# Attention kernel with per-domain queries: the on-chip copies of x in three batches an iteration instead of two

**Profiler page.** How to read it: one execution, slowest core, us unless ns; L and a number is a source line. 1 busy time by engine, 2 the same in 40 slices (tenths; PEclk the granted TensorE clock), 3 DMA queues, 4 the chain that set the end, 5 groups by cost and what they waited for, 6 DMA issues and landing times.

```text
span 8811.4 us, 330146 instructions
## 1 busy us (share of the span) xinstructions
PE 7720.8 (88%) x114183; PEld 6534.0 (74%) x114183; DVE 6290.0 (71%) x10883; ACT 6266.3 (71%) x12559; POOL 5757.1 (65%) x6421
## 2 busy tenths in 40 slices
PE   5888888889888889888988888988898888898886
PEld 4777777777777777777777777777777777777775
DVE  5577777777777777777777777777777777777776
ACT  2677777777777777777777777777777777777774
POOL 1466666666666666666666666666666666666666
PEclk8999999999999999999999999999999999999997
DMA  2455555555555555555555555555555555555553
GB/s 47 107 141 134 138 135 138 133 139 137 136 135 140 136 137 135 138 134 137 137 138 134 141 134 138 136 138 134 139 137 136 134 142 132 136 137 137 133 127 100
DMA packets 1965495, 1166.69 MB, mean 132 GB/s; under 512 B 1585936, under 2 KB 1839512, under 8 KB 1965459
## 3 DMA queue, kind: packets, MB, share of 16 engines
q1 hardware_dynamic: 1857747, 742.36, 37.4%
q0 software_dynamic: 107712, 423.86, 15.6%
HBM read 220.91 MB, written 216.28 MB: 50 GB/s over the span
## 4 chain that ended last, share of the span: by engine, by line
PE 54%; DMA 19%; SPq 9%; issue 7%; ACT 4%; POOL 4%; ACTq 2%; DVE 1%; POOLq 0%; DVEq 0%
DMA xsw<-xt 19%; PE ps_s L816 12%; PE ps_t L828 9%; PE ps_v L837 8%; PE ps_y L797 8%; SPq L288 7%; PE ps_y L854 7%; PE ps_pt L787 5%; PE ps_xt L773 3%; ACT xt L652 3%; SPq L290 2%; PE ps_bk L846 2%; POOL o_sb L381 1%; POOL n_sb L377 1%; ACTq L652 1%
## 5 line engine op out<-in xcount | busy, mean ns | idle before, releaser
L394 POOL TENSOR_TENSOR e_sb<-e_sb,sm 100x500 f32<-100x500 f32 x1650 | 1899.9, 1151 | 2155.6 <-DVE sm L590 2155.5
L816 PE MATMUL ps_s<-xbd,t_sb 128*100 128x100 f32 x16500 | 1902.9, 264 | 798.3 <-DMA xsw<-xt 786.3
L816 PEld LDWEIGHTS ps_s<-xbd,t_sb 128*100 128x100 f32 x16500 | 1627.5, 172 | 905.5 <-issue 831.5
L709 ACT ACTIVATE t_sb<-ps_t 128x500 f32<-128x500 f32 x1650 | 969.4, 587 | 1694.5 <-PE ps_t L828 1694.4
L602 DVE TENSOR_REDUCE mx<-ps_s 100x10 f32<-100x500 f32 x1650 | 1115.5, 676 | 921.1 <-PE ps_s L816 919.1
L587 DVE TENSOR_REDUCE sm<-e_sb 100x10 f32<-100x500 f32 x1650 | 1106.7, 671 | 677.6 <-ACT e_sb L725 633.1
L720 ACT ACTIVATE vbd<-ps_v 50x320 f32<-50x320 f32 x3300 | 1419.9, 430 | 92.2 <-PE ps_v L837 72.0
L837 PEld LDWEIGHTS ps_v<-wv,xbd 64*50 64x50 f32 x33000 | 1253.8, 130 | 267.1 <-issue 52.5
L797 PE MATMUL ps_y<-pt_sb,vbd 114*64 114x50 f32 x33000 | 1308.3, 226 | 0.0
L837 PE MATMUL ps_v<-wv,xbd 64*50 64x64 f32 x33000 | 1287.7, 225 | 0.0
L797 PEld LDWEIGHTS ps_y<-pt_sb,vbd 114*64 114x64 f32 x33000 | 1099.5, 138 | 217.2 <-issue 15.2
(11 more groups left out here) (109 smaller groups left out, 10004.3 us busy)
## 6 DMA issues: line engine op xcount, KB each, us to landing
yst<-yt SPq DMA_DIRECT2D x330, 625.0 KB, 4.0
xbd<-xt SPq DMA_DIRECT2D x660, 187.5 KB, 5.4
xsw<-xt SPq DMA_DIRECT2D x660, 187.5 KB, 5.5
a_sb<-a_tab SPq DMA_DIRECT2D x1650, 64.0 KB, 2.8
xbd<-xt SPq DMA_DIRECT2D x660, 125.0 KB
xsw<-xt SPq DMA_DIRECT2D x660, 125.0 KB
xin<-in_x,x_idx POOLq DMA_INDIRECT x660, 3.9
out_y<-o_sb,o_idx POOLq DMA_INDIRECT x660
```

The lines of the kernel that those rows point to most:

```text
L394: nc.gpsimd.tensor_tensor(v, v, r, ALU.mult).then_inc(S["e_norm"], 1)
L816: last = nc.tensor.matmul(ps_s[0:TOK, q * TOK:(q + 1) * TOK], t_sb[:, BUF3[b], q, :, :].rearrange("p r i -> p (r i)"), xbd[:, b, q, :, :]. ...
```

**Old kernel.**

| | us |
|---|---|
| median of three runs | 8797.77 |
| profiled execution | 8813.26 |
| its span | 8811.4 |
| TensorE matmuls busy | 7720.8 (88%) |
| VectorE, ScalarE, GpSimd busy | 6290.0, 6266.3, 5757.1 (71%, 71%, 65%) |
| mean granted clock of TensorE | 0.951 |

**Reference program.**

```python
keys   = einsum('bfe,eo->bfo', inputs, W_key)
values = einsum('bfe,eo->bfo', inputs, W_Value)
querys = einsum('bfe,beo->bfo', inputs, W_Query_domains[idx])      # a matrix per domain
scores = einsum('bihd,bjhd->bhij', q, k) / sqrt(HD)                # H = 2 heads, HD = 32
out = einsum('bhij,bjhd->bihd', softmax(scores), v).reshape(b, f, e)
out = relu(out + einsum('bfe,eo->bfo', inputs, W_Res))
out = (out - mean) * rsqrt(var + EPS) * ln_scale[idx] + ln_bias[idx]   # over the 64 numbers
```

**Patch.**

`X_LOADS` becomes three batches: chunks 0 and 1, chunks 2 and 3, chunk 4. Each batch waits for V of its own last chunk of the iteration before: chunk 1, chunk 3 and chunk 4 (before: chunk 2 and chunk 4). In SP's queue the first stays behind the query matrix of chunk 1, the second comes behind that of chunk 3 and ahead of `yst`, the third stays at the end. The bytes are the same; there are 12 DMAs of x an iteration instead of 8. Three semaphores `xb_in` take the place of two, so ScalarE's copy into `xt` (line 652) names three in its wait, in an instruction that it had before.

```diff
-X_LOADS = [(0, 3), (3, 5)]
-X_LOAD_OF = [0, 0, 0, 1, 1]
+X_LOADS = [(0, 2), (2, 4), (4, 5)]
+X_LOAD_OF = [0, 0, 1, 1, 2]
...
                         sp.wait_ge(S["xt_ev"], t // ITS * (ITS * 3))
                         sp.sem_inc(S["sp_go"], 1)
-                        ge(sp, S["v_mm"], (t - 5) * U - 2)
+                        ge(sp, S["v_mm"], (t - 5) * U - 3)
                         load_x(t, 0)
+                    if "front" in on and u == 3:
+                        ge(sp, S["v_mm"], (t - 5) * U - 1)
+                        load_x(t, 1)
                     if u == 3 and "bk" in on:
                         j = t - 11
...
                     if "front" in on and u == 4:
                         ge(sp, S["v_mm"], (t - 5) * U)
-                        load_x(t, 1)
+                        load_x(t, 2)
```

**Predicted.** TensorE was taken as bound by late x loads and the half clock behind them. Clean work 7455, block starts 112, new waits 172 and clock 43 made 7782 against 8540, so 8040 us forecast, range 7880 to 8300.

**Effect.** Change in run time: -8.4%.

| | before | after |
|---|---|---|
| median, us | 8799.43 (4 runs, 8794.0 to 8802.44) | 8060.26 (4 runs, 8058.88 to 8060.61) |
| profiled execution, us | 8813.26 | 8058.88 |
| mean granted clock of TensorE | 0.951 | 0.980 |

The ratio is 0.916, with a 95% interval of 0.9144 to 0.9176: 739 us less, against 758 forecast.

What follows compares the result with a forecast made beforehand.

Steps and rivals of the forecast that it cites:

- The ordinary stall: TensorE's wait for x before S of chunk 4 in ordinary iterations: 2.0 us, to go altogether.
- the gather of x: GpSimd's DMA traffic from slot 3, taken to cause much of the first batch's lateness: 8.5 us needed, 6.6 available.
- The rival that size hardly counts: Batch landing takes its time whatever the size; block starts keep 4.0 us of stall: 8190 us, chance 4%.
- Block starts: S's wait for x at 66 block starts falls from 4.0 to 1.7 us, 112 us in all.
- Next limit: Without the stall, VectorE's scaling and GpSimd's layer norm run late in slot 0: 264 x 0.65 = 172 us.
- PT waits 0.5 to 0.8 us: In ordinary iterations, PT would wait this long for GpSimd's norm, delayed by VectorE's late maximum.
- Clock: TensorE's half clock counted behind block starts alone, 0.38 us for each us of stall: 43 us.
- yst: Load now behind batch 1 in SP's queue: 4.8 us of delay covered, no cost; rival that it comes late, 4%.
- new waits: The sum's term for PT waiting on the norm in ordinary iterations: 172 us; a rival without it, 7870 us, 10%.

Runs made afterwards that it cites:

- size_only_b: Changed kernel with its smaller first batch (chunks 0 and 1) held to the old release, V of chunk 2: 8094.75 us, ratio 0.918.
- xout2_early: Changed kernel with ScalarE's last copy into xt moved ahead of its other copies in slot 4: 7959.16 us, ratio 0.903.
- later_scale2: later_scale with GpSimd's two output DMA issues also moved from slot 1 to slot 2, behind the norm there: 7910.26 us, ratio 0.898.
- small_nsb: Changed kernel with VectorE's scaling of n_sb for the second sample working on one of ten fields: 7918.79 us, ratio 0.900.
- later_scale: Changed kernel with VectorE's second-sample scaling behind slot 0's maximum and subtraction, GpSimd's second-sample bias and index copy behind slot 1's norm: 8144.19 us, ratio 0.924.
- small_affine: Changed kernel with GpSimd's layer-norm scale and bias for the second sample working on one of ten fields: 7901.08 us, ratio 0.896.

**Why the prediction was right, and where it missed.**

**The ordinary stall: right, but for half of the reason.** It went altogether, and S waits for x at block starts alone. The prediction argued from the release 5.65 us earlier. The run with the old release shows that most of the stall goes without it: the smaller batch alone leaves 0.42 us of 2.0. (The release alone cannot be run, as a batch with chunk 2 in it has to wait for V of chunk 2.) The prediction had the number for it, 4.4 us for a batch of two chunks, and did not ask what it gives at the old release (4.4 of the 6.6 us that the load had: no stall, or, in traffic, a small one).

The prediction put much of the lateness down to the gather of x, and no run moved the gather on purpose. The traces agree with it: from the first issue to S, in us, medians over the whole trace,

| | 4 x 187.5 KB (before) | 4 x 125 KB |
|---|---|---|
| ordinary iterations, gather issued 1.9 to 2.7 us ahead of the batch | 8.64 | 6.74 (size_only_b) |
| block starts, gather issued 5.5 us ahead | 6.83 | 5.04 (changed kernel) |

So the size is worth 1.8 to 1.9 us in either kind of iteration, and the kind 1.7 to 1.8 us at either size. The ten block starts of xout2_early where the gather comes late, at 6.7 us against 5.0, fit the same picture.

**The rival that size hardly counts** fell at this size: 2.0 us less from the first issue to S at the block starts shown, 1.8 in the median. By the Trainium skill ("DMA: Bandwidth & Descriptors", section "Anatomy of one DMA") a part of about 2.0 us that is independent of the size stands in each DMA, given there for the GpSimd path. The step from 125 to 62.5 KB, which saved only 0.52 us, with 2.31 us from the last issue to S (4069.90, 4072.21), agrees with such a part on SP's queue too; the step from 187.5 to 125 KB, 2.03 us, is far more than that section's rate gives.

**Block starts: 112 us forecast, 135 measured.** The landing 4.4 us after the first issue gave 1.7 us of stall. By the same 0.25 us between landing and S it was 4.64 at the block start shown (stall 1.90) and 4.8 in the median (5.04 - 0.25), and the mean stall was 2.05.

**Next limit: 172 us forecast, 132 measured, half of it at another place.** VectorE in n_sb's scaling and GpSimd in the layer norm were named, and cutting either short or moving them showed both. The step that failed is "PT waits 0.5 to 0.8 us": it followed the late maximum only as far as the norm. The first to wait is S of the next chunk, which writes the scores that VectorE is still reading. That takes 0.28 us, and what is left for PT is 0.30. Together they are 0.58, within the step's 0.5 to 0.8: when PT comes was right, and what holds it was right by half.

**Clock: 43 us forecast, 66 measured.** The price of 0.38 us for each us of stall was an average over long and short stalls of the kernel before. It is rather yes or no at each stall: about 1.5 us (24.09 - 22.56) behind 68% of them.

**yst: right for the time, too wide in its cover.** It costs nothing, but the cover of 4.8 us was that of an ordinary iteration. At block starts the lead is 7.2 us and the landing 4 to 5.

That the sum came out at 7782 against 7787 is luck, as the misses cancel: 40 us too many for the new waits, 23 too few for the block starts and 23 for the clock. The 20 us between 8040 and 8060.26 are mostly the step to the median: the profiled execution before ran 15.5 us above its median, that after at its own.

**What to carry to other kernels.**

When a transfer comes late, ask first what a smaller first piece would give at the old release; only then whether an earlier release is needed. When a stall goes, follow the late engine to everyone who waits for it, the writer of the buffer it still reads included, and look at the iteration with the special event (here the block start) for every cover that was counted on an ordinary one. An instruction moved within an in-order queue pushes back what stands behind it: moving the scaling paid only after the two DMA issues were moved too.

**What was not expected of the hardware.**

**The half clock does not follow the length of the stall alone.** Behind the 4.0 us stalls of the kernel before a stretch at 0.50 stood every time, and behind its 2.0 us stalls in 32 to 55% of cases, by iteration. Behind stalls of 2.0 us at block starts it stood in 68% (changed kernel, later_scale2), 77% (small_nsb, size_only_b), 47% (later_scale) and 15% (small_affine). Between small_affine and the others GpSimd's work differs, and no run here shows why that should change the clock. The cause stays open. The length counts at both ends: in xout2_early none of the 55 stalls of 0.85 to 1.4 us was followed by such a stretch, and each of the ten of 2.6 to 3.2 us was.

**The second cut in size gave little.** From first issue to use: 6.92, 4.89 and 4.37 us for 187.5, 125 and 62.5 KB a DMA (medians over the block starts 6.83, 5.04 and 4.36). The first is from the kernel before, the others from kernels with other work around them, so the steps are sizes, not a law.
